# A mixture-of-experts decoder: VectorE turns seven of eight pieces of the up products, and the scatter adds weighted results to rows that hold the residual

**Profiler page.** The page is one execution under the profiler, slowest core; times in us unless marked ns, Lnnn a source line. Parts: engine busy times, 40 slices in busy tenths (PEclk is TensorE's granted clock), DMA queues, the critical chain, the costliest instruction groups (busy, mean ns, idle before and its releaser), DMA issues. The chain is left out here.

```text
span 2181.7 us, 37723 instructions
## 1 busy us (share of the span) xinstructions
PE 1591.2 (73%) x9274; PEld 1045.4 (48%) x9275; DVE 1385.0 (63%) x4509; ACT 799.4 (37%) x1710; POOL 679.4 (31%) x903
## 2 busy tenths in 40 slices
PE   5979999579999947856565666566554258999990
PEld 4855555446776624433333333333332155666760
DVE  2544444444444435899999999999999443444436
ACT  1214444111111103747575757575765221111110
POOL 1321111023223214234444444444543402323221
PEclk9999999689999965878686868786765578999995
DMA  7400000311111124000000000000020051011103
GB/s 261 149 5 11 10 10 6 117 41 33 32 34 33 30 87 154 6 1 7 1 6 1 6 1 6 1 6 1 6 116 1 0 198 49 31 34 34 31 29 116
DMA packets 57878, 92.69 MB, mean 42 GB/s; under 512 B 5968, under 2 KB 47760, under 8 KB 57232
## 3 DMA queue, kind: packets, MB, share of 16 engines
q1 hardware_dynamic: 40944, 61.70, 8.1%
q0 software_dynamic: 7488, 20.46, 3.0%
q10 hardware_dynamic: 9312, 9.18, 1.4%
HBM read 74.81 MB, written 16.52 MB: 42 GB/s over the span
## 5 line engine op out<-in xcount | busy, mean ns | idle before, releaser
L1453 PE MATMUL c_t<-ident,c_prob 128*128 128x128 f32 x512 | 113.0, 360 | 305.8 <-POOL c_prob L1252 305.7
L1940 DVE MATCH_REPLACE8 w_up<-c_top,w_up 128x256 f32<-128x256 f32 x768 | 308.2, 408 | 1.6 <-issue 1.5
L1252 POOL TENSOR_TENSOR c_prob<-w_up,c_prob 128x512 f32<-128x512 f32 x128 | 162.6, 1270 | 447.6 <-ACT c_prob L1809 447.6
L2441 ACT ACTIVATE e_hid<-e_raw 128x512 f32<-128x512 f32 x156 | 98.3, 630 | 529.7 <-DVE e_raw L2471 529.7
L1936 DVE MAX8 c_top<-w_up 128x8 f32<-128x256 f32 x768 | 286.5, 413 | 3.3 <-DVE c_top L1936 3.2
L2391 PE MATMUL e_u<-w_up,e_xgT 128*128 x624 | 285.6, 601 | 1.9 <-DVE e_xgT L2451 1.4
L2412 PE MATMUL e_yb<-w_down,e_hidT 128*128 x1248 | 282.5, 379 | 1.1 <-DVE e_hidT L2459 1.1
L2412 PEld LDWEIGHTS e_yb<-w_down,e_hidT 128*128 128x128 f32 x1248 | 231.2, 190 | 30.7 <-issue 2.5
L1453 PEld LDWEIGHTS c_t<-ident,c_prob 128*128 128x128 f32 x512 | 72.9, 179 | 349.1 <-POOL c_prob L1252 291.5
L2471 DVE TENSOR_TENSOR e_raw<-e_u,r_bias_up 128x512 f32<-128x512 f32 x156 | 107.9, 692 | 147.3 <-PE e_u L2391 147.3
L1809 ACT ACTIVATE c_prob<-w_up,c_neg_max 128x256 f32<-128x256 f32 x256 | 115.8, 500 | 193.0 <-DVE w_up L1940 192.9
(11 more groups left out here) (315 smaller groups left out, 2841.1 us busy)
## 6 DMA issues: line engine op xcount, KB each, us to landing
w_up<-in_L_up SPq DMA_DIRECT2D x16, 1024.0 KB, 14.1
w_down<-in_L_down SPq DMA_DIRECT2D x16, 1024.0 KB, 12.0
r_bias_up<-in_L_b_up SPq DMA_DIRECT2D x2, 4096.0 KB, 18.6
c_cT<-in_ctxT SPq DMA_DIRECT2D x16, 256.0 KB, 2.7
x_rows<-x_all SPq DMA_DIRECT2D x2, 2048.0 KB, 8.9
w_down<-ys SPq DMA_DIRECT2D x16, 256.0 KB, 3.0
k_rows<-ys ACTq DMA_DIRECT2D x16, 256.0 KB, 2.8
x_all<-in_x ACTq DMA_DIRECT2D x1, 2048.0 KB, 13.0
```

The lines of the kernel that those rows point to most:

```text
L1252: nc.gpsimd.tensor_tensor(prob[:, u % 2, :, :], kept[:, u % 2, :, :], prob[:, u % 2, :, :], ALU.subtract).then_inc(c_p_ready, 1)
L1453: last = nc.tensor.transpose(t_bank[:, c:c + P], prob[:, u % 2, h, kt * P:(kt + 1) * P], g.ident[:, :])
L1940: last = nc.vector.match_replace(rest[:, u % 2, h, :], top8[:, u % 2, h, r, :], src[h], NEG)
L2441: nc.scalar.activation(hid[:, c * 512:(c + 1) * 512], raw[:, c * 512:(c + 1) * 512], func)\
```

**Old kernel.**

| what | value |
|---|---|
| median of 3 runs | 2184.01 us (2182.69 to 2188.93) |
| the profiled execution | 2183.49 us; span 2181.7 us |
| busy, share of the span | PE 1591.2 us (73%), DVE 1385.0 (63%), ACT 799.4 (37%), POOL 679.4 (31%) |
| 1900 to 2080 us, experts of layer 1 | PE busy without a gap, granted clock 0.94 over 1775 to 2080 us |
| `take` on PE, two 128x128 transposes | 0.38 us |
| `turn` on PE, eight 128x128 transposes | 1.04 us |
| weighing of layer 0's rows by DVE, in the attention that follows | four operations of 0.44 us for each of 8 batches |
| DVE in the attention of 950 to 1250 us | busy 291.5 of 300 us |

**Task.**

```python
# layer 0
logits = einsum('bsd,ed->bse', x, w_router);  top_vals, top_idx = top_k(logits, 2)
router_weights = softmax(top_vals)
h = gelu(einsum('eud,bsd->bseu', w_up, x) + b_up)          # U = 1024
down = einsum('edu,bseu->bsed', w_down, h) + b_down
x = layernorm(x + sum over the two chosen experts of router_weights * down)
# layer 1: the same with silu and a two-layer router, and its result has x added to it once more
y = xt + einsum('ne,end->nd', w, eo)
x = layernorm(x + y)
```

**Change tried.** The expert phase is pipelined anew. VectorE no longer adds the up bias; it reads the up product from PSUM and turns seven of its eight 128x128 pieces by 16 transposes of 32 partitions by 7x32 elements. ScalarE copies the eighth piece out, and TensorE turns that one alone. ScalarE then applies the activation to eight turned pieces, with the bias as a per-partition operand, copies the gathered and turned rows (`take`) in VectorE's place, and multiplies each result by its router weight. GpSimd fetches these 128 weights for each tile by a third indirect transfer, `weigh`, beside the gather and the scatter; gathers run four tiles ahead. The scatter adds its rows to `sums`, a tensor in HBM with one row for each token, which `place_phase` fills with the residual (twice the residual in layer 1). So the later stages read one row a token and normalise it: the weighing leaves `paired_attention`, and `combine_phase` goes, with a short norm at the end of the expert phase in its place. The up bias is loaded as 64 rows of 128 instead of a 4 MB broadcast. The diff, cut to its core:

```diff
+def place_phase(nc, g, tag, r, sums, weight_rows):
...
+                if r.layer == 1:
+                    for b in range(B):
+                        rows = g.x_all[:, b * QT * D:(b + 1) * QT * D]
+                        nc.gpsimd.tensor_tensor(rows, rows, rows, ALU.add).then_inc(doubled, 1)
...
+                    sp.wait_ge(doubled, B)
+                sp.dma_start(sums[N:N + P, :], g.x_all[:, 0:D]).then_inc(r.sums_stored, 16)
+                sp.dma_start(sums[0:N, :].rearrange("(t p) c -> p t c", p=P), fold(g.x_all[:, :], NT))\
+                    .then_inc(r.sums_stored, 16)
+                sp.wait_ge(weightsT_ready, 1)
+                sp.dma_start(weight_rows[0:TOPK * N, :].rearrange("(t p) c -> t (p c)", p=P), weightsT[:, :])\
+                    .then_inc(r.weights_stored, 16)
+                sp.wait_ge(r.weights_stored, 32)
...
+                def weigh(j):
+                    wait_reuse(pool, weight_loaded, j * 16)
+                    nc.gpsimd.tensor_copy(which[:, 0:1], r.results[:, bass.ds(j, 1)]).then_inc(which_ready, 1)
+                    pool.wait_ge(which_ready, j + 1)
+                    wait_reuse(pool, y_ready, j)
+                    pool.sem_inc(carrier, 1)
+                    pool.indirect_dma_start(out=weight[:, :], out_offset=None, in_=weight_rows[:, :],
+                                            in_offset=bass.IndirectOffsetOnAxis(ap=which[:, 0:1], axis=0))\
+                        .then_inc(weight_loaded, 16)
+
                 def scatter(j):
                     wait_reuse(pool, y_stored, j * 16)
-                    nc.gpsimd.tensor_copy(place[:, 0:1], r.results[:, bass.ds(j, 1)]).then_inc(place_ready, 1)
+                    nc.gpsimd.tensor_copy(place[:, 0:1], r.targets[:, bass.ds(j, 1)]).then_inc(place_ready, 1)
                     pool.wait_ge(place_ready, j + 1)
                     pool.wait_ge(y_ready, j + 1)
                     pool.sem_inc(carrier, 1)
-                    pool.indirect_dma_start(out=ys[:, :], in_=y[:, :], in_offset=None,
-                                            out_offset=bass.IndirectOffsetOnAxis(ap=place[:, 0:1], axis=0))\
-                        .then_inc(y_stored, 16)
-
-                for j in range(3):
+                    pool.indirect_dma_start(out=sums[:, :], in_=y[:, :], in_offset=None,
+                                            out_offset=bass.IndirectOffsetOnAxis(ap=place[:, 0:1], axis=0),
+                                            compute_op=ALU.add).then_inc(y_stored, 16)
+
+                for j in range(4):
                     gather(j)
-                gather(3)
+                weigh(0)
+                gather(4)
+                pool.wait_ge(r.sums_stored, 32)
                 scatter(0)
-                with pool.Fori(1, ROUTED - 3) as j:
-                    gather(j + 3)
+                weigh(1)
+                with pool.Fori(1, ROUTED - 4) as j:
+                    gather(j + 4)
                     scatter(j)
-                for j in range(ROUTED - 3, ROUTED):
+                    weigh(j + 1)
+                for j in range(ROUTED - 4, ROUTED):
                     scatter(j)
+                    if j + 1 < ROUTED:
+                        weigh(j + 1)
                 pool.wait_ge(y_stored, ROUTED * 16)
...
+                    sp.wait_ge(y_stored, ROUTED * 16)
+                    for b in range(B):
+                        sp.dma_start(fold(result_rows[:, b * QT * D:(b + 1) * QT * D], QT),
+                                     sums[b * S:(b + 1) * S, :].rearrange("(t p) c -> p t c", p=P))\
+                            .then_inc(rows_loaded[b], 16)
+                    for b in range(B):
+                        sp.wait_ge(scaled, b + 1)
+                        sp.dma_start(out[b * S:(b + 1) * S, :].rearrange("(t p) c -> p t c", p=P),
+                                     fold(g.x_all[:, b * QT * D:(b + 1) * QT * D], QT)).then_inc(stored, 16)
+                    sp.wait_ge(stored, B * 16)
...
+                    pe.wait_ge(rows_ready, j + 1)
+                    nc.tensor.transpose(t_bank[:, 0:P], piece[:, :], g.ident[:, :]).then_inc(turned_ps, 1)
...
+                def tile(j, s):
+                    up(j + 2, s)
+                    take(j + 3)
                     down(j)
-
-                each_tile(pe, tile, last_tile - 1)
-                turn(last_tile - 1)
-                up(last_tile)
-                down(last_tile - 1)
-                turn(last_tile)
-                down(last_tile)
+                    turn(j + 1)
+
+                each_pair_of_tiles(pe, tile, WHOLE)
+                up(LAST, 0)
+                down(WHOLE)
+                turn(LAST - 1)
+                turn_all(LAST, x_bank)
+                down(LAST - 1)
+                down(LAST, raw[0])
...
+                def keep_piece(j, s):
+                    act.wait_ge(up_ps, j + 1)
+                    act.wait_ge(turned_ps, j)
+                    nc.scalar.activation(piece[:, :], up_bank[s][:, BLOCKS * P:U], ACT.Copy).then_inc(rows_ready, 1)
+
+                def activate(j, s):
+                    e = act.value_load(r.expert[0:1, bass.ds(j, 1)], min_val=0, max_val=E - 1)
+                    act.wait_ge(raw_ready, j)
+                    wait_reuse(act, down_ps, j)
+                    for n in range(UC):
+                        src = raw[s][:, n, :] if n < BLOCKS else t_bank[:, 0:P]
+                        if n == BLOCKS:
+                            act.wait_ge(turned_ps, j + 1)
+                        last = nc.scalar.activation(hid[:, n, :], src, func,
+                                                    bias=bias_upT[:, bass.ds(e * UC + n, 1)])
+                    last.then_inc(hid_ready, 1)
...
+                def weighted(j):
+                    act.wait_ge(y_summed, j + 1)
+                    act.wait_ge(weight_loaded, (j + 1) * 16)
+                    wait_reuse(act, y_stored, j * 16)
+                    nc.scalar.activation(y[:, :], y_sum[:, :], ACT.Identity, scale=weight[:, 0:1]).then_inc(y_ready, 1)
...
+                def tile(j, s):
+                    keep_piece(j + 1, 1 - s)
+                    if isinstance(j, int) and j == 0:
+                        activate_turned(j, t_bank, hid)
+                    else:
+                        activate(j, s)
+                    take(j + 3)
+                    if not (isinstance(j, int) and j == 0):
+                        weighted(j - 1)
+
+                each_pair_of_tiles(act, tile, WHOLE)
+                keep_piece(LAST - 1, 1)
+                activate(WHOLE, 0)
+                weighted(WHOLE - 1)
+                keep_rows(LAST)
+                activate(LAST - 1, 1)
+                weighted(WHOLE)
+                activate_turned(LAST, x_bank, raw[0])
+                weighted(LAST - 1)
+                weighted(LAST)
...
+                def turned(j, s, first, end):
+                    for n in range(first, end):
+                        tokens, units = n // QUADS, n % QUADS
+                        src = fold(up_bank[s][tokens * QUAD:(tokens + 1) * QUAD, :], UC)
+                        last = nc.vector.transpose(
+                            raw[s][units * QUAD:(units + 1) * QUAD, 0:BLOCKS, tokens * QUAD:(tokens + 1) * QUAD],
+                            src[:, 0:BLOCKS, units * QUAD:(units + 1) * QUAD])
+                    if end == QUADS * QUADS:
+                        last.then_inc(raw_ready, 1)
...
                 def result(j):
-                    e = expert(j)
+                    e = dve.value_load(r.expert[0:1, bass.ds(j, 1)], min_val=0, max_val=E - 1)
                     dve.wait_ge(down_ps, j + 1)
-                    wait_reuse(dve, y_stored, j * 16)
-                    nc.vector.tensor_tensor(y[:, :], y_bank[:, 0:D], bias_down[:, bass.ds(e * D, D)],
-                                            ALU.add).then_inc(y_ready, 1)
-
-                dve.wait_ge(r.bias_loaded, 16)
+                    wait_reuse(dve, y_ready, j)
+                    nc.vector.tensor_tensor(y_sum[:, :], y_bank[:, 0:D], bias_down[:, bass.ds(e * D, D)],
+                                            ALU.add).then_inc(y_summed, 1)
...
+                def tile(j, s):
+                    ready(j + 2)
+                    turned(j + 2, s, 0, 8)
                     result(j)
-
-                each_tile(dve, tile, last_tile - 1)
-                turned(last_tile - 1)
-                add_bias(last_tile)
-                result(last_tile - 1)
-                turned(last_tile)
-                result(last_tile)
-
-
-def combine_phase(nc, g, tag, r, ys, twice, out):
-
...
+                    turned(j + 2, s, 8, QUADS * QUADS)
+
+                each_pair_of_tiles(dve, tile, WHOLE)
+                for n in range(3):
+                    result(WHOLE + n)
```

(162 more changed lines are left out.)

263 lines of the change are left out of this document (93 added, 170 removed).

**Outcome.** The edit cost 5.6% of the run time.

The changed kernel takes 2305.77 us (median of four runs, 2304.89 to 2311.7) against 2183.35 us before: a ratio of 1.0561, 95% interval 1.0536 to 1.0587. It is 122 us slower; 2245 us was forecast. The profiled execution after took 2311.7 us, its span is 2309.9 us.

What follows compares the result with a forecast made beforehand. TensorE was taken as the bound before, at 7.99 us a tile, and a loop of waits through GpSimd after, at 9.5 us. The sum was 2184 + 102 - 28 - 13 = 2245 us, range 2175 to 2305.

Steps and rivals of the forecast that it cites:

- the loop takes 9.5 us, and 68 tiles make +102 us: Expert tiles: waits from result through scatter, weigh, gather and take sum to 9.5 us, 1.5 more than before; +102 us.
- the scatter: Term of the GpSimd loop: 0.84 us from the result to the scatter's start, then 1.00 us for the scatter.
- The sum's other terms: GpSimd loop besides the scatter: weigh 2.0 us, gather 1.1, landing 2.9, take 0.8, ScalarE's copy and weighing about 0.42 each.
- the take on TensorE with its hand-over: Term of the GpSimd loop: TensorE's take of the gathered rows, 0.4 us, with hand-over perhaps 0.8.
- the other changes cost nothing: Changes outside the looping tiles, the end and layer 0's attention: taken as nothing.
- the attention behind layer 0 saves 13 us: Attention of layer 0, bound by VectorE: it loses 8 x 1.76 us, about 13 us.
- the end saves 28 us: End of the kernel, 47 us from the combine's first load: 28 us less with neither weighing nor a stage barrier.
- the loop through GpSimd sets the tiles: Expert tiles: scatter, weigh, gather, take and weighing must follow each other within a period, 9.5 us.
- without the loop, TensorE and VectorE would each allow a tile of about 7.1 us: Expert tiles: TensorE loses 0.9 of 7.99 us; VectorE's sixteen transposes and one result take at most 7.1 us.
- The way to the other side that was named: Expert tiles: delays overlap the copies, the loop closes in 7.5 us, kernel about 2115 us; faster was given 0.17.

**Why the prediction had the direction right and the size wrong.**

The main cause of the 122 us is an order of issue. In the changed kernel GpSimd issues the gather of tile j+5 behind the scatter of tile j and the fetch of the weights of j+1, and ScalarE weighs the result of tile j+1 only after it has copied the rows of that gather. So scatter, fetch, gather, landing, take and weighing follow each other once a tile, and the tiles take 9.9 us where they took 7.99. With the gather issued one tile earlier, and nothing else changed, the kernel took 2192.05 us and not 2305.77: 114 of the 122 us. The prediction named this loop, so its direction was right by its mechanism; the sizes of its terms failed, the loop's first.

- Said: the loop takes 9.5 us, and 68 tiles make +102 us. This is the first step that failed: the loop measured 9.9 us, and the two stretches of tiles +134 us. The term that was mis-sized is the scatter. Its 1.00 us was read from a scatter that only writes; the one that adds took 1.62 us, and with the scatter overwriting the rows instead of adding, in one run, the loop took 9.06 us and the kernel 2244.6 us. Of the 0.8 us between the loops 0.6 stand in GpSimd's own times; the other 0.2 go with stretches at half TensorE's clock, which that run hardly had, and aren't explained further. The sum's other terms were together 0.4 us too high, most of it the take on TensorE with its hand-over (0.8 us taken, 0.5 measured). So two errors of opposite sign partly cancelled, by luck.
- Said: the other changes cost nothing. Wrong, by 24 us, and the second step that failed. From the first gather to the first scatter it takes 8.0 and 9.6 us longer: three tiles' rows are taken and multiplied before the first down products, and by the program's order the first scatter waits until the rows of a fifth tile are taken. In layer 1, VectorE stood for 6.96 us beside GpSimd's doubling of the residual, and that stage is 6.2 us longer; in layer 0, without the doubling, the same stage is 0.5 us longer.
- Said: the attention behind layer 0 saves 13 us (the four operations of 0.44 us in 8 batches are 14). It saved 2.3. Of VectorE's saved weighing only 7.8 us appeared at the stage's start (21.1 us from the last scatter to the first copied rows before, 13.3 after), and 5.5 of these were lost again later in the stage. Where they went wasn't tried. The stage took 974.3 us before, in one trace; with the changed attention it took 965.6 to 974.3 us in six traces, so the saving itself is no firmer than that.
- Said: the end saves 28 us. It saved 35.3.
- Said: the loop through GpSimd sets the tiles. Right, and seen from the program's order alone. Four more transposes a tile on VectorE, 1.7 us, didn't lengthen the kernel (2295.2 us in one run). Moving ScalarE's weighing ahead of its copy of the next rows, which cuts the loop at another place, gained only 21 us (2284.62 us).
- Said: without the loop, TensorE and VectorE would each allow a tile of about 7.1 us. As VectorE's work this held: one transpose of 32x224 elements took 0.41 us, sixteen 6.80 us. But the prediction counted the work and not where VectorE's result stands. With the gather a tile earlier alone, the tiles took 8.24 us, because the down products wait for a result that VectorE computes behind eight transposes. With that result ahead of the transposes as well, the tiles took 7.53 us and the kernel 2136.54 us, 2.2% less than before the change.

With measured terms the sum is 134 + 17.6 + 6.7 - 2.3 - 35.3 = 121 us, against the 122 us between the medians. The 2245 us named come from 102 in place of 134, none in place of 24, 13 in place of 2 and 28 in place of 35.

The way to the other side that was named, delays overlapped so that the loop closes in 7.5 us, didn't occur: the 0.8 us ahead of each indirect transfer appear in full in every tile. What does give 7.5 us is that the loop no longer closes once a tile, together with VectorE's result ahead of its transposes.

**What to carry to other kernels.**

When a pipeline is rewritten, write the order of each engine in a row and follow one buffer through them: where a chain of waits comes back to its start after one tile, its summed latencies are a floor for the tile, however idle all engines are. Prefetch depth counts from the consumer: gathering four tiles ahead of the scatter in place of three was no gain, since the weighing moved a tile back and the take a tile forward. Price an operation by a row of the same operation; a transfer that adds is not a transfer that writes.

**What the runs showed of the hardware.**

- An indirect scatter of 128 rows of 1 KB occupied GpSimd for 1.62 us with addition, 1.00 without, and the copy of indices behind it took 0.78 us in place of 0.20, starting before the scatter's record ends.
- Before and after the change, every gather and scatter started about 0.8 us after the last thing it waited for, its own engine's copy included (0.78 to 0.94 us), and the fetch of the weights 0.81 us after its copy (median). It then held GpSimd for 1.0 us, but for the scatter that adds and the first gather of a layer (1.12 to 1.23 us). Three a tile make GpSimd's order matter.
- A VectorE operation on two SBUF inputs of 16 elements a partition ended only when eight GpSimd operations were done: 6.96 us, and 0.19 without them. All six traces with the doubling show it (6.96 to 6.97 us), and before the change it took 0.19 us in both layers. The Trainium skill, page "SBUF — State Buffer", section "Who interferes with whom", says that such an operation contends with a GpSimd operation that reads SBUF. The same page, section "SBUF: two separate sides", says that whichever starts first has the shared ports for the whole instruction and the other is blocked. The trace agrees, and shows more: the operation began 0.09 us after the second GpSimd operation and stood through six further ones of 1.0 us that began after it.
- The granted clock in 1930 to 2080 us was 1.00 (2.4 GHz) before, with TensorE always busy, and 0.94 after, a mean of stretches at 1.00 and at 0.50 (1.2 GHz), with TensorE idle for 25 of 150 us. With the gather earlier it was 1.00 again, at 13.5 us of idle time; with the scatter that only writes it was 1.00 too, at 22.2 us, in one run. So the idle time in all doesn't tell the clock.
